# A four-layer graph network on one core: a new order of all steps, new PSUM tiles, and first loads in the order of their use

## What was changed

`WALK` lists the same steps in another order and with other lags for some, and `PLACES` gives the steps to other PSUM tiles. The first pair's `x` and edges are now loaded with the first weights instead of behind them, the weights are placed in the walk before the step that uses them, and the parameter vectors are loaded in two lots: L0's behind the third weight, the others near the last weights. TensorE waits for each weight where it first uses it, and no longer for six at the start and for all before L1; other engines wait for the parameters at their first use.

```diff
+FIRST_WEIGHT = {"mL0": 0, "mR0": 1, "H0": 2, "mL1": 3, "mR1": 4, "H1": 5}
+L0_ROWS = ("L0_b0", "L0_b1", "L0_a", "L0_c")
+L0_COLS = ("L0_a", "L0_c")
...
 PLACES = {
-    0: "L0.H1 L3.S1 L0.C1 L2.hr0 L3.S3 L3.X3 L3.T L2.hl1 L2.hs1 L0.mL0 L0.U0 L0.H0 L1.P0 L3.K",
-    1: "L0.U1 L2.S0 L2.hl0 L2.C0 L3.X2 L3.P1 L2.hr1 L3.Y L1.S1 L1.X1 L1.S2 L0.C0 L1.X3 L3.V L1.Y",
-    2: "L2.I L3.S2 L2.X0 L1.I L1.Q L2.T0 L0.I L1.S0 L0.mR0 L1.X0 L1.S3 L3.Q L1.P1 L0.mL1",
-    3: "L3.S0 L3.X0 L2.hs0 L3.X1 L3.P0 L1.K L2.S1 L2.X1 L2.C1 L1.V L3.I L1.X2 L0.T0 L1.T L0.mR1",
+    0: "L2.I L2.hr0 L2.hl0 L1.I L1.Q L0.I L2.hl1 L1.S1 L1.X1 L1.S3 L1.S2 L1.P0 L3.K L0.mL1 L3.S0",
+    1: "L2.S0 L3.X1 L3.P0 L1.K L2.S1 L0.mL0 L0.H0 L1.X2 L1.P1 L3.S1",
+    2: "L0.H1 L0.C1 L3.X0 L2.X0 L2.C0 L3.X3 L3.P1 L2.hr1 L2.X1 L2.C1 L0.mR0 L0.U0 L3.I L3.Q L0.T0 L1.T "
+       "L1.Y",
+    3: "L3.S2 L3.S3 L2.hs0 L3.X2 L2.T0 L3.T L3.Y L2.hs1 L1.S0 L1.V L1.X0 L0.C0 L1.X3 L3.V L0.mR1 L0.U1",
 }
...
 WALK = """
-    ---L3:V.hi -L0:mR1.hi --L1:Y.res --L1:Y.stats --L1:Y.root --L1:Y.shift --L1:Y.norm -L0:mR1.lo -L0:H1 ---L3:S0
-    --L2:I ---L3:S0.add -L0:H1.out ---L3:S0.max --L2:I.hi --L2:I.lo -L0:U1 -L0:U1.mask ---L3:S1 ---L3:S2
-    ---L3:S0.exp ---L3:X0 ---L3:S1.add -L0:U1.add -L0:U1.exp ---L3:S1.max --L2:S0 ---L3:X0.hi -L0:U1.adj
-    ---L3:S2.add ---L3:X0.lo -L0:C1 --L2:load -L1:load --L2:S0.max L0:edges -L0:C1.ctx --L2:hs0 -L0:C1.stats
-    ---L3:V.lo --L2:S0.exp -L0:C1.root -L0:C1.center -L0:C1.apply -L0:F.res -L0:F.stats L0:load --L2:hr0 -L0:F.root
-    --L2:hl0 --L2:S0.delta --L2:S0.diag -L0:F.shift --L2:hr0.out --L2:X0 --L2:hs0.out ---L3:S1.exp ---L3:S3
-    --L2:X0.mask ---L3:X1 --L2:hl0.out -L0:F.norm ---L3:S2.max -L1:I ---L3:S3.add --L2:hr0.bias -L1:I.hi -L1:I.lo
-    --L2:C0 ---L3:X1.hi -L1:Q ---L3:X1.lo ---L3:S3.max ---L3:xb ---L3:S2.exp --L2:C0.ctx ---L3:S3.exp ---L3:P0
-    --L2:C0.stats ---L3:X2 ---L3:X3 -L1:xb L0:masks -L1:Q.hi ---L3:X2.hi ---L3:P0.out --L2:C0.root -L1:K
-    -L1:Q.stack_hi -L1:Q.lo ---L3:X3.hi --L2:C0.shift ---L3:X2.lo --L2:C0.norm --L2:T0 -L1:K.hi --L2:T0.relu
-    ---L3:X3.lo ---L3:P1 -L1:K.lo L0:I ---L3:P1.out --L2:T0.hi ---L3:T --L2:T0.lo ---L3:T.hi --L2:S1 -L1:K.stack_hi
-    ---L3:T.lo --L2:S1.max -L1:K.stack_lo --L2:hr1 L0:I.hi --L2:S1.exp --L2:hr1.out --L2:S1.delta L0:I.lo
-    --L2:hr1.bias --L2:hl1 --L2:S1.diag ---L3:Y --L2:X1 --L2:hl1.out ---L3:Y.res --L2:X1.mask ---L3:Y.stats
-    -L1:Q.stack_lo --L2:hs1 --L2:hs1.out -L1:S1 -L1:S1.add ---L3:Y.root ---L3:Y.shift -L1:S1.max --L2:C1
-    ---L3:Y.norm -L1:S1.exp -L1:S0 --L2:C1.ctx L0:mL0 -L1:S0.add -L1:X1 L0:mL0.hi --L3:load -L1:X1.hi L0:mR0
-    -L1:S0.max --L2:C1.stats --L2:C1.root --L2:C1.center -L1:V --L2:C1.apply L0:mR0.hi -L1:X1.lo L0:mL0.lo
-    L0:mR0.lo -L1:S0.exp --L2:F.res L0:U0 --L2:F.stats L0:U0.mask -L1:X0 -L1:S2 --L2:F.root -L1:V.out -L1:X0.hi
-    --L2:F.shift -L1:V.hi L0:H0 L0:U0.add -L1:X0.lo -L1:S2.add ---L3:store L0:U0.exp -L1:S3 -L1:S2.max --L2:F.norm
-    L0:H0.out -L1:S3.add L0:U0.adj -L1:S3.max --L3:I -L1:V.lo --L3:I.hi --L3:I.lo -L1:S2.exp L0:C0 L0:C0.ctx
-    -L1:S3.exp -L1:P0 L0:C0.stats --L3:Q -L1:X3 -L1:X2 L0:C0.root --L3:Q.hi -L1:P0.out -L1:X3.hi L0:C0.shift
-    -L1:X2.hi -L1:X3.lo --L3:K --L3:Q.stack_hi L0:C0.norm --L3:K.hi --L3:K.stack_hi -L1:X2.lo L0:T0 --L3:Q.lo
-    L0:T0.relu --L3:K.lo -L1:P1 --L3:V -L1:P1.out --L3:K.stack_lo L0:T0.hi -L1:T L0:T0.lo --L3:V.out -L1:T.hi
-    L0:mL1 -L1:T.lo L0:mL1.hi -L1:Y L0:mL1.lo --L3:Q.stack_lo L0:mR1
+    -L0:U1.add --L1:Y.norm ---L3:S0.add ---L3:S0.max -L0:U1.exp -L0:H1 --L2:I -L0:H1.out ---L3:S1.add -L0:U1.adj
+    ---L3:S1.max --L2:I.hi ---L3:V.lo --L2:I.lo ---L3:S0.exp ---L3:S1.exp ---L3:S2 -L0:C1 -L0:C1.ctx --L2:S0
+    ---L3:X0 --L2:hr0 -L0:C1.stats ---L3:X0.hi --L2:S0.max --L2:S0.exp -L0:C1.center -L0:C1.root ---L3:S2.add
+    --L2:S0.delta --L2:hr0.out ---L3:X1 ---L3:S3 -L0:C1.apply --L2:hl0 ---L3:X0.lo ---L3:S3.add --L2:X0 --L2:hs0
+    ---L3:X1.hi -L0:F.res -L0:F.stats --L2:hr0.bias --L2:X0.mask -L0:F.root --L2:hl0.out -L0:F.shift ---L3:S2.max
+    -L0:F.norm --L2:C0 ---L3:S2.exp -L1:I --L2:S0.diag ---L3:X1.lo ---L3:P0 -L1:load -L1:I.hi L0:load --L2:hs0.out
+    ---L3:S3.max ---L3:S3.exp ---L3:X2 -L1:I.lo -L1:Q ---L3:P0.out -L1:xb --L2:C0.ctx ---L3:X3 ---L3:X2.hi
+    --L2:C0.stats --L2:C0.root ---L3:X2.lo -L1:Q.hi --L2:C0.shift -L1:K ---L3:X3.hi -L1:Q.lo L0:edges ---L3:X3.lo
+    --L2:C0.norm --L2:T0 --L2:T0.relu --L3:load ---L3:P1 ---L3:P1.out L0:I --L2:T0.hi ---L3:T -L1:K.hi ---L3:T.hi
+    --L2:T0.lo L0:I.hi -L1:K.lo ---L3:T.lo --L2:hr1 L0:I.lo ---L3:Y --L2:S1 ---L3:Y.res --L2:S1.max --L2:S1.exp
+    --L2:hl1 ---L3:Y.stats -L1:Q.stack_hi -L1:Q.stack_lo --L2:S1.delta -L1:K.stack_lo -L1:K.stack_hi --L2:hr1.out
+    --L2:hl1.out --L2:X1 --L2:hs1 --L2:hr1.bias --L2:S1.diag ---L3:Y.root --L2:X1.mask --L2:hs1.out -L1:S1
+    ---L3:Y.shift -L1:S1.add --L2:C1 -L1:S0 -L1:S1.max --L2:C1.ctx --L2:C1.stats L0:mL0 --L2:C1.root -L1:S0.add
+    -L1:S1.exp L0:mL0.hi -L1:X1 ---L3:Y.norm -L1:S0.max ---L3:store L0:mR0 -L1:X1.hi L0:masks L0:mL0.lo
+    --L2:C1.center --L2:C1.apply -L1:X1.lo -L1:V L0:mR0.hi L0:mR0.lo --L2:F.res -L1:V.out L0:U0 -L1:S0.exp
+    --L2:F.stats -L1:X0 L0:U0.mask -L1:S3 -L1:S3.add --L2:F.root --L2:F.shift -L1:S3.max L0:U0.add -L1:X0.hi L0:H0
+    -L2:load -L1:V.hi L0:U0.exp --L2:F.norm L0:U0.adj -L1:S2 L0:H0.out --L3:I --L3:I.hi -L1:V.lo -L1:X0.lo
+    -L1:S2.add L0:C0 -L1:S2.max -L1:P0 --L3:I.lo L0:C0.ctx --L3:Q -L1:S3.exp -L1:P0.out -L1:S2.exp --L3:Q.hi -L1:X3
+    -L1:X3.hi -L1:X2 --L3:K --L3:xb L0:C0.stats -L1:X2.hi L0:C0.root --L3:Q.lo L0:C0.shift --L3:Q.stack_hi
+    L0:C0.norm -L1:X3.lo --L3:K.hi --L3:Q.stack_lo --L3:K.stack_hi -L1:X2.lo L0:T0 -L1:P1 --L3:V L0:T0.relu
+    L0:T0.hi -L1:P1.out --L3:K.lo L0:T0.lo -L1:T L0:mL1 L0:mL1.hi --L3:K.stack_lo -L1:T.hi --L3:V.out L0:mR1
+    -L1:T.lo --L3:V.hi -L1:Y L0:mR1.hi L0:mL1.lo L0:mR1.lo L0:U1 -L1:Y.res -L1:Y.stats L0:U1.mask --L3:S0 --L3:S1
+    -L1:Y.root -L1:Y.shift
 """
...
         def with_weights(walk, k):
-            takes = [step[0] == "L0" and step[1] not in ("load", "edges", "masks", "I") for step in walk]
-            weights = [("W", str(n), "", None) for n in range(len(WEIGHTS))]
+            mixed = []
+            def take_up_to(n):
+                while weights_mixed["n"] < min(n, len(WEIGHTS)):
+                    mixed.append(("W", str(weights_mixed["n"]), "", None))
+                    weights_mixed["n"] += 1
             if k == 0:
-                loads = [step for step in walk if step[:2] in (("L0", "load"), ("L0", "edges"))]
-                mixed, others = loads + weights[:L0_WEIGHTS], weights[L0_WEIGHTS:]
-                mixed_in["n"] = min(sum(takes), len(others))
-            else:
-                loads, mixed, others = [], [], weights[L0_WEIGHTS + mixed_in["n"]:]
-            for step, take in zip(walk, takes):
-                if step not in loads:
-                    assert step[0] == "L0" or step[1] == "load" or not others
-                    mixed.append(step)
-                    if take and others:
-                        mixed.append(others.pop(0))
-            assert k == 0 or not others
+                weights_mixed["n"] = 0
+            for step in walk:
+                kind, job, part, _ = step
+                if kind == "L0" and job in FIRST_WEIGHT and not part:
+                    take_up_to(FIRST_WEIGHT[job] + 1)
+                elif kind == "L0" and (job, part) == ("I", "hi"):
+                    take_up_to(1)
+                elif kind != "L0" and part != "load" and job != "load":
+                    take_up_to(len(WEIGHTS))
+                mixed.append(step)
+                if kind == "L0" and part and part not in ("add", "adj", "root"):
+                    take_up_to(weights_mixed["n"] + 1)
             return mixed
-        mixed_in = {"n": 0}
...
-            for n in range(3):
-                load_weight(n)
+            def load_params(names_of_rows, names_of_cols, loaded):
+                for name in names_of_rows:
+                    sp.dma_start(rows[name][:, :], vectors[name].unsqueeze(0).to_broadcast([P, D])).then_inc(loaded, 16)
+                for name in names_of_cols:
+                    sp.dma_start(cols[name][:, :], vectors["col_" + name]).then_inc(loaded, 16)
+            sp.dma_start(x0[:, :, :], x_pairs[0]).then_inc(x0_loaded.sem, 16)
+            load_weight(0)
+            load_weight(1)
+            sp.dma_start(adj0[:, :, :], adj_pairs[0]).then_inc(adj0_loaded.sem, 16)
+            sp.dma_start(adjt0[:, :, :], adjt_pairs[0]).then_inc(adj0_loaded.sem, 16)
+            load_weight(2)
...
-                    if n == L0_WEIGHTS - 3:
-                        for name, tile in rows.items():
-                            sp.dma_start(tile[:, :], vectors[name].unsqueeze(0).to_broadcast([P, D]))\
-                              .then_inc(params_loaded, 16)
-                        for name, tile in cols.items():
```

(74 more changed lines are left out.)

## The computation

```python
x = _layernorm(x + _L0_gnn_ref(x, adj, ...), axis=-1)   # two rounds of gated attention over the edges
x = _layernorm(x + _L1_gnn_ref(x, adj, adj, ...), axis=-1)   # 12-head attention, bias 2 * adj
x = _layernorm(x + _L2_gnn_ref(x, adj, ...), axis=-1)   # two rounds of directed graph convolution
x = _layernorm(x + _L3_gnn_ref(x, adj, ...), axis=-1)   # 12-head attention, bias adj
```

```python
u = jnp.einsum('bid,bjd->bij', h, h) / temper
a = jax.nn.softmax(u, axis=-1)
delta = a * adjacency_matrix
attn = delta / (jnp.sum(delta, axis=-1, keepdims=True) + 1e-10)
hl = h @ wl.T + b_l
hs = h @ ws.T + b_s
hr = h @ wr.T + b_r
diag_a = jnp.diagonal(attn, axis1=1, axis2=2)
ctx = jnp.einsum('bij,bjd->bid', attn * upper, hl) + diag_a[..., None] * hs + jnp.einsum('bij,bjd->bid', attn * lower, hr)
```

```python
scores = jnp.einsum('bqhd,bkhd->bhqk', q, k) * scale + bias
p = jax.nn.softmax(scores, axis=-1)
out = jnp.einsum('bhqk,bkhd->bqhd', p, v).reshape(b, n, h)
```

## The kernel as it stood

| | |
|---|---|
| median of 3 runs | 3441.31 us (3439.71 to 3443.63) |
| profiled execution, its own time / its span | 3443.6 us / 3441.8 us |
| TensorE busy (matmul) | 3046.7 us, 89% of the span |
| VectorE / ScalarE / GpSimd busy | 2595.8 / 1641.9 / 670.0 us |
| middle of the run, 1500 to 2300 us: TensorE / VectorE busy | 738.50 / 630.65 us |
| chain that ended last, by engine | PE 73%; DVE 15%; issue 5%; ACT 4% |
| mean granted TensorE clock | 0.951 of full speed |

### One profiled run, no edit

One profiled execution on the slowest core, in us unless ns is written; L12 is line 12 of the kernel. 1 busy time (PEld: TensorE's weight loads), 2 busy tenths in 40 slices (PEclk: granted clock), 3 DMA queues, 4 the chain that ended last, 5 costly groups with the idle time before them and its releaser, 6 DMA issues.

```text
span 3441.8 us, 74991 instructions
## 1 busy us (share of the span) xinstructions
PE 3046.7 (89%) x27392; PEld 2312.3 (67%) x27392; DVE 2595.8 (75%) x5398; ACT 1641.9 (48%) x3413; POOL 670.0 (19%) x654
## 2 busy tenths in 40 slices
PE   3589999999989999999999989999998999999974
PEld 2466676776767776667677767676766767767753
DVE  4467787777778778778878878777877877777763
ACT  3234554554454555445455445455545545444542
POOL 0112222112122112222211212211222211121210
PEclk7899999999999999999999999999999999999986
DMA  6011111111111111111111111111111111111100
GB/s 183 25 27 43 41 38 39 41 40 32 46 37 35 42 42 34 41 41 37 40 42 37 35 46 37 35 41 43 32 42 42 35 42 41 36 36 46 31 24 23
DMA packets 244253, 142.12 MB, mean 41 GB/s; under 512 B 29312, under 2 KB 243840, under 8 KB 243840
## 3 DMA queue, kind: packets, MB, share of 16 engines
q1 hardware_dynamic: 243840, 136.70, 15.0%
HBM read 48.50 MB, written 12.58 MB: 18 GB/s over the span
## 4 chain that ended last, share of the span: by engine, by line
PE 73%; DVE 15%; issue 5%; ACT 4%; DMA 1%; SPq 1%; DVEq 1%; POOL 0%; ACTq 0%; POOLq 0%
PE ps L542 54%; PE ps L671 6%; PE ps L720 4%; PE ps L569 3%; PE ps L660 2%; DVE sc L1148 2%; PE ps L712 2%; DVE L_small L1087 2%; ACT h_s L825 1%; DVE expu L1085 1%; DVE L_ht_lo L962 1%; DVE L_small L1091 1%; DVE h_s L1108 1%; PE ps L736 1%; PE ps L734 1%
## 5 line engine op out<-in xcount | busy, mean ns | idle before, releaser
L542 PE MATMUL ps<-w_hi,L_ht_hi 128*128 128x384 f16 x1536 | 505.0, 329 | 29.0 <-issue 27.3
L542 PE MATMUL ps<-w_lo,L_ht_hi 128*128 128x384 f16 x1536 | 504.5, 328 | 0.0
L542 PE MATMUL ps<-w_hi,L_ht_lo 128*128 128x384 f16 x1536 | 504.2, 328 | 0.0
L860 ACT ACTIVATE sc<-sc,L_neg_max 128x128 f32<-128x128 f32 x1536 | 471.3, 390 | 65.4 <-DVE L_neg_max L1135 65.4
L1283 POOL TENSOR_TENSOR L_small<-L_small,neg_half 128x2 f32<-128x2 f32 x192 | 144.6, 753 | 1487.4 <-DVE L_small L1203 816.8
L720 PE MATMUL ps<-ident,sc 128*128 128x128 f32 x1536 | 226.8, 295 | 157.2 <-DVE h_s L1108 132.5
L542 PE MATMUL ps<-a_ht_hi,w_hi 128*128 128x256 f16 x1152 | 316.8, 275 | 7.3 <-DVE a_ht_lo L955 4.7
L542 PE MATMUL ps<-L_ht_hi,w_hi 128*128 128x256 f16 x1152 | 317.9, 276 | 5.4 <-DVE L_ht_lo L962 3.5
L542 PE MATMUL ps<-L_ht_lo,w_hi 128*128 128x256 f16 x1152 | 317.6, 276 | 0.0
L542 PE MATMUL ps<-L_ht_hi,w_lo 128*128 128x256 f16 x1152 | 317.3, 275 | 0.0
L542 PE MATMUL ps<-a_ht_lo,w_hi 128*128 128x256 f16 x1152 | 316.4, 275 | 0.0
(11 more groups left out here) (146 smaller groups left out, 7877.1 us busy)
## 6 DMA issues: line engine op xcount, KB each, us to landing
stack_q<-qk_hi SPq DMA_DIRECT2D x512, 48.0 KB, 2.0
stack_k<-qk_hi SPq DMA_DIRECT2D x512, 48.0 KB, 2.0
adj<-adj SPq DMA_DIRECT2D x128, 128.0 KB, 2.2
x<-x SPq DMA_DIRECT2D x32, 384.0 KB, 3.2
stack_k<-qk_lo SPq DMA_DIRECT2D x256, 48.0 KB, 2.0
stack_q<-qk_lo SPq DMA_DIRECT2D x256, 48.0 KB, 2.0
out<-x SPq DMA_DIRECT2D x32, 384.0 KB, 2.5
adjt<-adj_t SPq DMA_DIRECT2D x32, 128.0 KB, 2.2
```

The costliest lines, as they stand in the source:

```text
L542: mm = pe.matmul(tile, a(k), b(k), start=(k == 0 and n == 0), stop=(k == C - 1 and n == 2))
L860: e = act.activation(sc[:, b % 2, h, :], sc[:, b % 2, h, :], ACT.Exp, bias=neg_max[kind][:, b, h:h + 1])
```

## A guess before measuring

The prediction took TensorE to bound the steady part; 3441 us less 115 in the turns and 25 at the start gave about 3300, and some further idle time shrinking made it 3295 us, range 3235 to 3375.

## Timing with the edit

The kernel now needs 2.6% less time.

The kernel takes 3350.82 us (3347.53 to 3352.2) against 3440.51 us, a ratio of 0.9738 with a 95% interval of 0.9723 to 0.9752: 90 us faster.

A forecast was written before the change was run, and what follows sets the result against it.

The forecast's parts named there:

- TensorE is the limit and the collision is its main wait: Steady part: TensorE busy 738.5 of 800 us; per turn it waits 4.4 us behind VectorE operations running beside `hr0.bias` and `xb`.
- The wait goes: TensorE's wait before transpose `L3.X1` for the PSUM tile freed by `L2.hs0.out`, 132.5 us in 30 waits, disappears.
- 30 turns save 115 us: Steady turns: removing the wait saves about 130 us, counted as 115 because other steps move and short waits return.
- short waits of a few tenths: Steady turns: after the change, only waits of a few tenths of a microsecond come back elsewhere.
- About 25 us at the start: Start: of 35 us TensorE waits for six weights and for `mL0` and `mR0`, about 25 us go.
- The way to the other side: New order puts VectorE and ScalarE chains before a TensorE step: 5 us new waits per turn, 3455 us; chance of slower 0.06.

## Afterwards

### Why the prediction was right, and where its sum was off

The time lay in the range (3235 to 3375 us), 56 us above the forecast of 3295 us. Two sizes were wrong in opposite directions, so the hit is in part luck.

**The main cause.** The change gained 90 us in two parts. With the new loads alone, and the old order, the kernel took 3406 us, 34 us less; the new order and tiles brought the other 55. In the old order two short VectorE operations in each turn (of two elements, in about half of the turns one of them of 128x128) fell beside two GpSimd passes of 128x768 that add a bias, `hr0.bias` and `xb`, and TensorE stood 4.4 us behind them: 132.5 us in all, none after. It gained no more because the new order puts two other VectorE operations beside one of these passes. With only a wait added that starts the pass behind those two operations, all work kept, the kernel took 3261 us, or 0.9485 of the time before against 0.9738 for the change as it is. Which of the moves took the old wait away (the VectorE steps, `xb`, or the PSUM tile of the transpose) was not tried apart.

**TensorE is the limit and the collision is its main wait: right.** With both passes cut to two elements in the old order, so that the biases are left out, and nothing else changed, a turn fell from 101.8 to 96.7 us and the kernel took 3295 us. The cut also shortens GpSimd's queue. The added wait, which makes that queue later, shows for the new order that the queue costs little (3261 us against 3252 with `hr.bias` cut short); for the old order this is inferred.

**The wait goes: right.** Its row is gone from the list.

**30 turns save 115 us: the term that was mis-sized.** The 26 turns that can be measured between like rows saved 56.9 us, 2.2 us per turn where 3.8 were counted, and 0.5 of these were there with the loads alone. The step that failed is that only "short waits of a few tenths" come back: of the wait of 4.4 us, 3.4 us came back. The prediction looked at where the change moves the steps that collided, and not at what the moved passes meet in their new places. The pass `hr1.bias` starts when ScalarE's copy `hr1.out` ends, just as VectorE takes `S1.delta`: 1.88 us for a 128x128 operation that takes 0.29 us elsewhere, and TensorE's transpose behind it waits 1.47 us. `hr0.bias` meets the second half of L0's `C1.apply`, so that its two halves take 2.70 us instead of 1.15, and steps behind them come late. Taking these two away is worth 3.2 us per turn (99.6 to 96.4 us): 2.6 of idle time and 0.7 of busy time.

**What was left out on the other side.** The wait of 4.4 us cost more than its length: behind it the granted clock was 0.50 for 3 us, where it was 0.98 ahead of it. Over the 26 turns TensorE's busy time fell by 1.2 us per turn for the same work, while the mean clock rose from 0.97 to 0.99; its idle time fell by 1.0 us. These are the 2.2 us measured. The prediction had no such gain. Over 30 turns it is about 35 us (an estimate, 30 times 1.2 us); without it the time would have come to some 3385 us, over the range.

**About 25 us at the start: right.** By the store of the third pair, 26.4 us were gained. The new loads with the old order gained 22 us there (3406 us in all).

**The way to the other side.** New waits of 5 us per turn were named as what could make the kernel slower (the sum given for it, 3455 us, should be 3451: 3441 - 140 + 150). They came, with 3.4 us per turn, and did not outweigh the rest.

**Mending one place was not enough.** With the two-element steps moved behind other work in the old order, the wait on `hs0.out` fell from 4.4 us to at most 0.2, but 3.4 us came back at the next step, whose input hung on another two-element operation held by the same passes; the kernel took 3414.5 us.

### What to carry to other kernels

When an order is changed to part two engines that hold each other, list what each long GpSimd pass meets in its new place, and not only whether the old pair is parted. A start that hangs on another engine's end (`hr.bias` on ScalarE's copy) drifts to wherever that engine puts it; one wait that ties it to the end of the VectorE step it must not meet gained another 90 us here (3351 to 3261 us), as much as the whole change. Here the wait on the limiting engine cost its length and what the clock lost behind it, but taking it away alone gained only 26 us of its 132, because another stood close behind.

### What the runs showed of the hardware

A GpSimd pass holds some VectorE operations and not others. With the added wait, `sc<-adj,ps` ran in 0.94 us inside `hr0.bias`, while `L_h_l<-L_h_l,x` behind it, begun 0.3 us before the end of the pass, took 1.13 us instead of 0.95. In the steady turns of all seven traces (400 to 2900 us) every VectorE operation that was held read two tensors from SBUF; those with one tensor in PSUM, and those that read one tensor alone, kept their time. The Trainium skill, "SBUF — State Buffer", sections "SBUF: two separate sides" and "Who interferes with whom", says that a VectorE operation with two SBUF inputs and a GpSimd operation that reads SBUF exclude each other for a whole instruction, whichever starts first. The trace agrees, in both directions: `hr0.bias`, starting 0.06 us behind the first half of `C1.apply`, itself took 2.22 us instead of 1.80.

A small operation is held as long as a larger one: two elements took 1.75 us instead of 0.16, 128x128 elements 1.88 us instead of 0.29. And the clock behind the wait of the kernel before reads as follows (length, busy times, then the granted clock; 0.50 is the lower of TensorE's two levels, 1.2 GHz of 2.4):

```profile
1509.00:1515.00 6.00, 0.95 (x10) 0.59 (x8) 5.77 (x14) 0.99 (x2) 4.42 (x3) 0.98 0.18 61
1515.00:1518.00 3.00, 2.99 (x13) 2.95 (x14) 3.00 (x4) 0.45 (x2) 0.09 (x1) 0.50 0.00 0
1518.00:1520.00 2.00, 2.00 (x7) 1.12 (x6) 1.35 (x3) 2.00 (x5) 2.00 (x2) 0.96 0.00 0
```

Ahead of the fall TensorE had stood 4.46 us. In the old order with two steps moved it stood 3.51 us, and the clock was 0.51 for 3 us. Behind shorter waits of the kernel after it went both ways: it stayed at 1.00 behind one of 2.63 us, and was 0.55 for 3.4 us behind one of 2.98 us. In the kernel with the added wait it was 0.56 for 3.4 us behind 2.47 us, but stayed at 1.00 behind 2.77 us, so the length of the wait alone does not tell.
